# Four edits of a four-layer gated cross-attention stack: a later start of the key blocks, block transposes in the last attention, table sets asked for in advance, and a weight load moved behind a read back

## The chip, the cores and the metric

The kernel runs on 1 core of a Trainium2 chip, in one launch. The metric is the time of an execution on the device in microseconds. The times given for a kernel are the median of its runs. One further execution is taken by the hardware profiler; its own time stands beside its span, and the span is what the profile divides up.

## The reference

x has shape (2, 512, 128), the context (2, 77, 128). Four layers are run one after the other, each of an attention to the context and a feed-forward, both behind a layer norm of x and a gate:

```python
x = x + jnp.tanh(g_xattn[0]) * _L0_xattn_ref(_layernorm(x), ctx_1024, ...)   # one head of 128
x = x + jnp.tanh(g_ffn[0]) * _L0_ffn_ref(_layernorm(x), ...)                 # 128 to 512 to 128, fp8 hidden
x = x + jnp.tanh(g_xattn[1]) * _L1_xattn_ref(ctx_1024, ctx_1024, _layernorm(x), ...)   # 16 heads, exp features
x = x + jnp.tanh(g_ffn[1]) * _L1_ffn_ref(_layernorm(x), ...)                 # 8 experts, top 2, F = 512
x = x + jnp.tanh(g_xattn[2]) * _L2_xattn_ref(_layernorm(x), ctx_1024, ...)   # 16 heads, softmax
x = x + jnp.tanh(g_ffn[2]) * _L2_ffn_ref(_layernorm(x), ...)                 # 8 experts, top 1, F = 352
x = x + jnp.tanh(g_xattn[3]) * _L3_xattn_ref(_layernorm(x), ctx_1024, ctx_1024, mask_BxS2_ff1, ...)
x = x + jnp.tanh(g_ffn[3]) * _L3_ffn_ref(_layernorm(x), ...)                 # 8-bit quantised
```

The last attention is linear: queries, keys and values are projected and layer-normed, queries and keys are floored at zero plus 1e-6, then each of the 16 heads (8 columns each) multiplies its query by the head's key-value product and divides by the query's product with the key sums. The projection that follows is called the dense layer here.

## The kernel before

The five engines run five programs of their own, each written out in order, and meet through semaphores. The 1024 tokens are 8 tiles of 128 partitions, 4 for each of the two batches (NT = 8, TPB = 4, B = 2). Each half layer begins with a norm: VectorE takes statistics (L1256, L1259), GpSimd makes 1/sqrt (`rstds`, L373 and L374), VectorE writes y tile by tile (L1265) and counts the semaphore "y" up, TensorE turns y by transposes (L515), ScalarE copies them out as yT (L998). `link` (L1238 on VectorE, L365 on GpSimd) makes an engine wait for its own instruction before it issues the next one. All matmuls are issued by the helper `mm` (L497), and all two-operand VectorE work by `tt` (L1245), so those lines gather many places.

**The key blocks.** The 16-head attentions need the keys spread into a block form, kblk1 and kblk2: the keys repeated along the heads times a mask. GpSimd builds both ahead of time, behind `halves(v2, ...)` and ahead of `norm(2)`: four instructions of 616 columns (L456) and two of 1232 (L460). They read kf and k2T, which ScalarE writes early, and the scores of the first head attention wait for the first four ("kblk").

**The first feed-forward** (`ffn0`) starts when y and yT of norm 1 are done. VectorE casts b2 to half precision first (L1301), then multiplies four value blocks in PSUM with a mask of SBUF (`value_block`, L1331). TensorE interleaves the products that those need with the hidden products; the third one waits for the first mask to have been applied.

**The experts.** SyncE writes y out as token rows, GpSimd fetches each tile of 128 rows by an indirect DMA (L426), TensorE, ScalarE (Silu at L1146) and VectorE compute it, and GpSimd scatters the result rows (L441). Behind the last scatters `results_in` (L333) reads them back in four DMAs of two tiles each, and VectorE adds them to x (L1536, L1541). The down weights of the second expert stage, d2_sb, take the place of the first ones, d1_sb; SyncE loads them (L343) when the last product of the first stage is done, ahead of `results_in(0)`.

**The last attention** (`att3`). bank[1] and bank[2] hold the projected queries; ScalarE scales them (L1190), TensorE turns them, ScalarE writes q3T (L1194), VectorE floors it (`floor`, L1630), TensorE multiplies it with kvb, and VectorE divides (`a3_of`, L1641) into a3, with tokens in the partitions. The dense layer needs a3 with the columns in the partitions, a3T. This kernel gets it by `spread_tile` (L284: each tile is written out eight times under a mask, 1024 columns; three tiles of a batch on VectorE, the fourth on GpSimd) and `regrouped` (L901: for each tile eight matmuls with a constant matrix `regroup` that gather the columns in PSUM). ScalarE copies a3T out (L1198). `dense` (L928) adds the bias by a matmul of one row with 512 columns and then four products. VectorE then takes the variance of o3 (`var3`, L1615, L1618), scales it, adds it to x and takes the next norm's statistics, all of batch 0 ahead of all of batch 1.

ScalarE holds one set of function tables at a time. The program has no load of its own; the build puts one ahead of the first activation that needs another set. The order of functions is Identity, Exp, Tanh, Exp, Silu, Exp, Silu and then functions of any set.

## Time and profile before

| | |
|---|---|
| median of 3 runs | 432.98 us (432.27 to 433.0) |
| profiled execution, its time | 433.19 us |
| its span | 431.4 us |
| busy in the span: TensorE | 307.7 us (71%) |
| busy: VectorE | 256.8 us (60%) |
| busy: ScalarE | 163.6 us (38%) |
| busy: GpSimd | 163.2 us (38%) |
| chain that ended last, by engine | TensorE 46%, VectorE 27%, issue 8%, DMA 8%, GpSimd 6%, ScalarE 5% |

In the rows PE is TensorE's matmuls and PEld its weight loads, DVE is VectorE, ACT ScalarE, POOL GpSimd, SPq the queue of SyncE. Times are microseconds from the start of the span. "Idle before" with a name behind an arrow says how long the engine stood and what ended it. L12 is line 12 of the kernel. A tile in the common scratch area is called arena in the rows, whatever its name in the code. Four-byte matmuls appear as two instructions each, transposes as one. The clock granted to TensorE is given as a share of 2.4 GHz, 0.50 being 1.2 GHz.

### The profile page before, as it was taken

Reading aid. Unit: us, or ns where it says so; the run is one execution under the profiler, and the core shown is the slowest. Engines: PE = TensorE matmul, PEld = TensorE weight load, DVE = VectorE, ACT = ScalarE, POOL = GpSimd, SP = SyncE. Lnnn points to the kernel's source line nnn. Section 1 sums busy time; section 2 is a strip of 40 time slices with the busy share of each in tenths; the row PEclk is TensorE's granted clock in tenths of the full one; section 3 lists DMA queues with packets and bytes.
Section 4 is the critical chain, followed back from the end, with each engine's and each line's share of the span. In section 5 each row is a group of like instructions: output and inputs, shape, how many; then the busy total and the mean of one; then the engine's idle time right before and its main releaser. Section 6 shows DMA issues by size and latency. Waiting matters only on the chain.

```text
span 431.4 us, 6318 instructions
## 1 busy us (share of the span) xinstructions
PE 307.7 (71%) x2053; PEld 218.2 (51%) x2053; DVE 256.8 (60%) x748; ACT 163.6 (38%) x362; POOL 163.2 (38%) x185
## 2 busy tenths in 40 slices
PE   3961948998752979999941999773598915697443
PEld 2541424776641456666741467663376714596212
DVE  2579283999576244454327699856133335766886
ACT  2420512888310434444410388720354502200162
POOL 1448050333312247666321434430557623722202
PEclk9995766999855899999995699955699975699565
DMA  8993000000030002112142000000211220000001
GB/s 272 436 424 134 2 0 0 2 2 3 9 89 12 26 19 51 44 43 44 31 165 99 0 2 2 2 24 24 38 30 51 52 67 0 0 2 1 0 2 49
DMA packets 12691, 24.29 MB, mean 56 GB/s; under 512 B 1714, under 2 KB 9908, under 8 KB 11892
## 3 DMA queue, kind: packets, MB, share of 16 engines
q1 hardware_dynamic: 10228, 18.90, 11.9%
q0 software_dynamic: 2432, 4.99, 4.9%
q8 instruction: 18, 0.29, 0.3%
q14 instruction: 13, 0.11, 0.1%
HBM read 19.29 MB, written 4.59 MB: 55 GB/s over the span
## 4 chain that ended last, share of the span: by engine, by line
PE 46%; DVE 27%; issue 8%; DMA 8%; POOL 6%; ACT 5%; SPq 0%; DVEq 0%; POOLq 0%; ACTq 0%
PE bank L497 37%; DVE arena L1245 5%; DVE mx L1351 4%; DVE y L1265 4%; DMA arena<-token_rows,row_from 3%; PE bank L515 3%; PE bank L823 3%; POOL result_rows L441 2%; DVE stats L1256 2%; DMA result_rows<-arena,row_to 2%; POOL arena L426 2%; DMA x<-x_in 2%; PE bank L684 1%; ACT yT L998 1%; DMA arena<-result_rows 1%
## 5 line engine op out<-in xcount | busy, mean ns | idle before, releaser
L1245 DVE TENSOR_TENSOR arena<-arena,bank 128x512 f32<-128x512 f32 (+1 forms) x38 | 23.6, 621 | 53.2 <-PE bank L497 52.2
L515 PE MATMUL bank<-pack_a_sb,y 128*128 128x128 f32 x64 | 17.3, 416 | 51.7 <-DVE y L1265 49.6
L426 POOL DMA_INDIRECT arena<-token_rows,row_from x38 | 37.0, 974 | 38.6 <-DVE row_from L1484 27.6
L405 POOL TENSOR_TENSOR arena<-arena 128x512 f16<-128x512 f32 (+1 forms) x32 | 28.6, 916 | 60.7 <-ACT arena L1096 60.7
L441 POOL DMA_INDIRECT result_rows<-arena,row_to x38 | 37.6, 990 | 32.6 <-DVE arena L1512 27.6
L497 PE MATMUL bank<-kblk,arena 128*128 128x385 f32 (+3 forms) x112 | 41.8, 519 | 1.6 <-ACT arena L1065 0.9
L497 PE MATMUL bank<-u_sb,arena 128*128 (+1 forms) x108 | 40.0, 482 | 3.2 <-DVE arena L1737 3.2
L998 ACT ACTIVATE yT<-bank 128x512 f32<-128x512 f32 x16 | 9.6, 598 | 81.5 <-PE bank L515 81.5
L515 PEld LDWEIGHTS bank<-pack_a_sb,y 128*128 128x128 f32 x64 | 11.3, 184 | 57.3 <-issue 41.3
L497 PE MATMUL bank<-g_sb,arena 128*128 x76 | 37.3, 573 | 2.0 <-ACT arena L1140 1.8
L497 PE MATMUL bank<-d_sb,arena 128*128 (+1 forms) x274 | 37.1, 276 | 1.5 <-DVE arena L1512 1.4
L497 PEld LDWEIGHTS bank<-d_sb,arena 128*128 128x128 f32 (+1 forms) x274 | 33.6, 192 | 2.3 <-issue 2.3
L1146 ACT ACTIVATE arena<-bank 128x512 f32<-128x512 f32 (+1 forms) x38 | 20.7, 544 | 36.6 <-PE bank L497 36.6
L1351 DVE TENSOR_REDUCE mx<-bank 128x5 f32<-128x385 f32 (+1 forms) x48 | 27.7, 576 | 10.6 <-PE bank L497 10.3
L1265 DVE TENSOR_SCALAR y<-x,mv,rstd 128x128 f32<-128x128 f32 x64 | 28.4, 507 | 5.3 <-POOL rstd L374 5.3
L497 PEld LDWEIGHTS bank<-kblk,arena 128*128 128x128 f32 x112 | 21.6, 212 | 16.3 <-issue 13.6
L1245 DVE TENSOR_TENSOR arena<-bank,mx 128x385 f32<-128x385 f32 (+1 forms) x48 | 28.1, 585 | 1.6
L373 POOL TENSOR_TENSOR rstd<-mv,eps 128x4 f32<-128x4 f32 x16 | 3.2, 203 | 68.1 <-DVE mv L1259 68.1
L1512 DVE COPY arena<-bank 128x128 f32<-128x128 f32 x38 | 11.1, 292 | 29.8 <-PE bank L497 29.8
L1081 ACT ACTIVATE arena<-arena 128x385 f32<-128x385 f32 (+1 forms) x48 | 25.9, 545 | 5.8 <-DVE arena L1245 5.0
L497 PEld LDWEIGHTS bank<-u_sb,arena 128*128 128x128 f32 (+1 forms) x108 | 18.4, 182 | 19.0 <-issue 12.1
L1091 ACT ACTIVATE arena<-bank 128x512 f16<-128x512 f32 (+1 forms) x48 | 24.9, 519 | 1.9 <-PE bank L684 1.7
(266 smaller groups left out, 624.2 us busy)
## 6 DMA issues: line engine op xcount, KB each, us to landing
g_sb<-gate SPq DMA_DIRECT2D x1, 2048.0 KB, 16.2
u_sb<-up SPq DMA_DIRECT2D x1, 2048.0 KB, 19.7
d_sb<-down SPq DMA_DIRECT2D x1, 2048.0 KB, 23.9
token_rows<-y SPq DMA_DIRECT2D x6, 256.0 KB, 2.3
d_sb<-down SPq DMA_DIRECT2D x1, 1536.0 KB, 8.4
g_sb<-gate SPq DMA_DIRECT2D x1, 1408.0 KB, 26.7
u_sb<-up SPq DMA_DIRECT2D x1, 1408.0 KB, 29.6
pack_d_sb<-pack_d SPq DMA_DIRECT2D x1, 1175.0 KB, 11.1
```

Of the source, the lines that this page charges most:

```text
L405: pool.tensor_tensor(prT[:, t % 2, 1, c0 * P:c1 * P], prF[:, c0 * P:c1 * P], prT[:, t % 2, 0, c0 * P:c1 * P], ALU.subtract)\
L426: pool.indirect_dma_start(xsl[:, s % XR, :], None, token_rows[k], row_of(row_from, s))\
L441: pool.indirect_dma_start(result_rows[k], row_of(row_to, s), ysl[:, s % YR, :], None)\
L497: return pe.matmul(o, lhsT=l, rhs=r, start=start, stop=stop, skip_group_check=True)
L515: ins = pe.transpose(ps[:, t * P:t * P + P], y[:, TPB * b + t, :], ident)
L998: act.activation(yT[:, b, :], bank[yT_bank(l)][:, :], ACT.Copy).then_inc(sem("yT"), 1)
L1081: act.activation(pr[:, t % 2, h0 * CTX:h1 * CTX], sh[:, h0:h1, :] .rearrange("p h k -> p (h k)"), ACT.Exp, scale=scale).then_inc(sem("pr"), 1)
L1091: act.activation(prT[:, t % 2, 0, c0 * P:c1 * P], bank[2 + j][:, 0:(c1 - c0) * P], ACT.Copy)\
L1146: act.activation(sg[:, odd, 0:F], bank[4 + 2 * odd][:, 0:F], ACT.Silu).then_inc(sem("sg"), 1)
L1245: return dve.tensor_tensor(o, a, b, op)
L1265: dve.tensor_scalar(y[:, t, :], xs[l][:, t, :], mv[:, t, 0:1], rstd[:, t:t + 1], ALU.subtract, ALU.mult).then_inc(sem("y"), 1)
L1351: link(dve.tensor_reduce(mx[:, t % 2, h0:h1], s_ps, AX.X, ALU.max))
```

## The change

1. GpSimd waits for all 16 y tiles of norms 0 and 1 ahead of the key blocks.
2. The last attention has its a3 turned by VectorE's block transposes (32 by 32) and four TensorE transposes for each batch. `spread_tile`, the regroup matrix, its 0.5 MB load and its 64 matmuls are gone. a3 is written in another order of columns, its products go to banks 5, 6 and 7, 0, and the dense layer of batch 0 no longer waits for a3 of batch 1.
3. Four activations of one column are added for ScalarE, each of a function of the set that comes next: at the start (Exp), ahead of the tiles of either expert stage (Silu), and behind the last tile of the first one (Exp).
4. SyncE loads the second down weights behind `results_in(0)` instead of ahead of it.

```diff
@@ gpsimd
             halves(v2, v2s, "v2", B)
+            pool.wait_ge(sem("y"), 2 * NT)
             for g in range(2):
                 pool.wait_ge(sem("kf"), g + 1)
...
                     gated_bias(6, "beta", 3)
-                    for b in range(B):
-                        pool.wait_ge(sem("a3"), b + 1)
-                        if b:
-                            pool.wait_ge(sem("spread_used"), TPB)
-                        spread_tile(pool, b, TPB - 1).then_inc(sem("spread_last"), 1)
@@ sync
-            sp.dma_start(regroup[:, :], regroup_in).then_inc(sem("regroup_in"), 16)
...
             tokens_out(0)
+            results_in(0, TILES1)
             sp.wait_ge(sem("moe_down"), TILES1)
             sp.dma_start(d2_sb, down2).then_inc(sem("d2_in"), 16)
-            results_in(0, TILES1)
             tokens_out(1)
@@ tensor, att3
-                    if b == 1:
-                        regrouped(0, 0)
-                        pe.wait_ge(sem("q3"), B)
                     pe.wait_ge(sem("q3T"), b + 1)
                     for t in range(TPB):
-                        ins = mm(bank[A3_BANK[b] + t // 2][:, (t % 2) * 256:(t % 2) * 256 + D + HEADS],
+                        ins = mm(bank[A3_BANK[b][t // 2]][:, (t % 2) * 256:(t % 2) * 256 + D + HEADS],
                                  q3T[:, b, t * P:t * P + P], kvb[:, b, :])
                     ins.then_inc(sem("a3_ps"), 1)
+                def regrouped(b):
+                    pe.wait_ge(sem("a3"), b + 1)
+                    turned = bank[3 + b][:, :].rearrange("p (h i j k r) -> p i r k j h", h=HEADS, i=2, j=2, k=4)
+                    for i in range(2):
+                        for r in range(2):
+                            ins = pe.transpose(turned[:, i, r, :, :, :], aR[:, b, i, r * D:r * D + D], ident)
+                    ins.then_inc(sem("a3T_ps"), 1)
                 def dense(b):
-                    pe.wait_ge(sem("a3"), B)
...
-                for t in range(1, TPB):
-                    regrouped(0, t)
-                regrouped(1, 0)
+                regrouped(0)
                 dense(0)
-                for t in range(1, TPB):
-                    regrouped(1, t)
+                regrouped(1)
                 dense(1)
@@ scalar
+            def table_set(i, func):
+                act.activation(tableset[:, i:i + 1], eps5[:, 0:1], func)
...
                     prep3_kv_in()
+                table_set(1 + k, ACT.Silu)
...
                 if k == 0:
+                    table_set(3, ACT.Exp)
                     prep3()
...
-                    act.wait_ge(sem("spread_used"), TPB * (b + 1))
+                    act.wait_ge(sem("a3T_ps"), b + 1)
                     act.activation(a3T[:, b, :], bank[3 + b][:, :], ACT.Copy).then_inc(sem("a3T"), 1)
...
+            act.wait_ge(sem("pool_k"), 3)
+            table_set(0, ACT.Exp)
             prep0()
@@ vector, att3
-                        ins = tt(a3[:, i, :].rearrange("p (h e) -> p h e", h=HEADS),
+                        ins = tt(a3[:, 2 * b + t // 2, :, t % 2, :].rearrange("p e h -> p h e"),
                                  pairs[t // 2][:, t % 2, 0:D].rearrange("p (h e) -> p h e", h=HEADS),
                                  over(z3[:, i, :], HD), ALU.mult)
+                    link(ins)
+                    for i in range(2):
+                        ins = dve.transpose(aR[:, b, i, :].rearrange("p (r e) -> p e r", e=HD),
+                                            a3[:, 2 * b + i, :, :, :].rearrange("p e j h -> p e (j h)"))
                     ins.then_inc(sem("a3"), 1)
-                    dve.wait_ge(sem("a3"), b + 1)
                 a3_of(0)
-                for t in range(TPB - 1):
-                    spread_tile(dve, 0, t).then_inc(sem("spread"), 1)
-                    if t == 0:
-                        floor(1)
+                floor(1)
                 a3_of(1)
-                for t in range(TPB - 1):
-                    dve.wait_ge(sem("spread_used"), t + 1)
-                    spread_tile(dve, 1, t).then_inc(sem("spread"), 1)
```

## Rows read from the trace of the kernel before

**Rows 1.** Chain of waits, the first feed-forward: start, us, what.

```profile
42.81 11.60 PE bank L497 x72
```

**Rows 2.** Instructions of y (ns min/median/max), then time lines of GpSimd and VectorE.

```profile
L1265 DVE TENSOR_SCALAR y<-x,mv,rstd x4: 334/380/10019, 31.4 to 41.9; 128x128 f32<-128x128 f32 x4
...
31.40 10.88 DVE L1265 TENSOR_SCALAR y<-x,mv,rstd 128x128 f32<-128x128 f32 x4 [0.41 <-POOL rstd L374]
42.20 0.22 DVE L1301 CAST b2q<-rows 128x128 f16<-128x128 f32 x1
...
31.82 0.72 POOL L414 TENSOR_TENSOR v2s<-arena,v2s 77x288 f16<-77x288 f32 x1
32.51 4.75 POOL L456 TENSOR_TENSOR kblk<-arena,pack_c_sb 128x616 f32<-128x616 f32 x4
37.22 4.46 POOL L460 TENSOR_TENSOR kblk<-arena,pack_c_sb 128x1232 f32<-128x1232 f32 x2
```

**Rows 3.** VectorE's helper line in the second head attention, and one GpSimd pair there.

```profile
L1245 DVE TENSOR_TENSOR arena<-bank,mx x24: 557/557/641, 242.1 to 277.1; 128x385 f32<-128x385 f32 x16, 128x462 f32<-128x462 f32 x8
L1245 DVE TENSOR_TENSOR arena<-bank,arena x8: 680/680/692, 249.4 to 280.7; 128x512 f16<-128x512 f32 x8
...
250.12 1.79 POOL L405 TENSOR_TENSOR arena<-arena 128x512 f16<-128x512 f32 x2 [7.34 <-ACT arena L1096]
```

**Rows 4.** Behind the expert stages: the weight load on SyncE's queue, and the chain.

```profile
219.31 0.62 SPq L343 DMA_DIRECT2D d_sb<-down  x1
...
219.89 6.26 DMA result_rows<-arena,row_to
226.22 2.68 DMA arena<-result_rows
...
348.54 2.24 DMA result_rows<-arena,row_to
```

**Rows 5.** ScalarE's time line at two table changes, and VectorE's beside the first.

```profile
242.82 1.28 ACT L1081 ACT_TABLE_LOAD   x1 [3.45 <-DVE arena L1245]
244.12 1.59 ACT L1081 ACTIVATE arena<-arena 128x462 f32<-128x462 f32 x3
...
308.29 0.46 ACT L1146 ACTIVATE arena<-bank 128x352 f32<-128x352 f32 x1 [0.41 <-PE bank L497]
...
244.59 0.56 DVE L1245 TENSOR_TENSOR arena<-bank,mx 128x385 f32<-128x385 f32 x1
```

**Rows 6.** The last attention: one piece of the chain, then lines of VectorE and TensorE.

```profile
374.16 22.01 PE bank L497 x156
...
370.96 0.29 DVE L1646 TENSOR_SCALAR z<-bank 128x32 f32<-128x32 f32 x2 [0.28 <-PE bank L497]
...
371.87 0.88 DVE L1245 TENSOR_TENSOR arena<-bank,z 128x128 f32<-128x128 f32 x4
...
374.23 1.28 DVE L1630 TENSOR_SCALAR arena<-arena 128x512 f32<-128x512 f32 x1
...
388.69 0.89 DVE L1615 BATCH_NORM_STATS2 stq<-bank 128x6 f32<-128x128 f32 x4 [3.73 <-PE bank L497]
...
393.75 0.38 DVE L1259 BATCH_NORM_AGGREGATE mv<-stats 128x2 f32<-128x6 f32 x4
...
357.94 1.15 PE L515 MATMUL bank<-pack_a_sb,y 128*128 128x128 f32 x4 [10.01 <-DVE y L1265]
365.41 2.08 PE L497 MATMUL bank<-pack_d_sb,yT 128*128 128x128 f32 x8 [0.69 <-ACT yT L998]
377.73 1.64 PE L497 MATMUL bank<-kvb,arena 128*128 128x144 f32 x8
386.45 1.12 PE L497 MATMUL bank<-rows,pack_d_sb 1*128 1x512 f32 x2
387.50 1.16 PE L497 MATMUL bank<-pack_d_sb,arena 128*128 128x128 f32 x8
```

**Rows 7.** Two microseconds of the last attention: busy time per engine, TensorE's granted clock.

```profile
378.00:380.00 2.00, 2.00 (x16) 2.00 (x16) 1.97 (x5) 0.00 (x0) 0.00 (x0) 0.82 0.00 0
```

More of the change, by code:

```diff
@@ L69, with build @@
 ROW_AT, ROW_LEN = layout(ROWS)
-def build(nc, x_in, packs, rows_in, gate1, up1, down1, gate2, up2, down2, sel_in, regroup_in, token_rows, result_rows,
+def build(nc, x_in, packs, rows_in, gate1, up1, down1, gate2, up2, down2, sel_in, token_rows, result_rows,
           out):
@@ L117, in build @@
         eps5 = sb("eps5", [P, NT])
+        tableset = sb("tableset", [P, 4])
         eps6 = sb("eps6", [P, NT])
@@ L246, in build @@
         z3 = sb("z3", [P, NT, HEADS])
-        a3 = region([P, NT, D])
+        a3 = region([P, 2 * B, HD, 2, HEADS])
         a3T = region([P, B, S])
@@ L257, in build @@
         at[0] = prep3_at
-        spread = region([P, TPB, HD, HEADS, 8])
-        regroup = sb("regroup_sb", [P, HD * P])
+        aR = region([P, B, 2, 2 * D])
         f1qT, f2qT = (u1_sb[:, E1 - 1, F1 // 2 * i:F1 // 2 * i + F1 // 2].bitcast(BF16)
@@ L280, in build @@
         block = ctx.enter_context(nc.Block())
-        A3_BANK = (5, 1)
-        def spread_tile(eng, b, t):
-            return eng.tensor_tensor(spread[:, t, :, :, :],
-                                     a3[:, TPB * b + t, :].rearrange("p (h e) -> p e h", h=HEADS).unsqueeze(3)
-                                     .to_broadcast([P, HD, HEADS, 8]),
-                                     w("mask16").unsqueeze(1).unsqueeze(1).to_broadcast([P, HD, HEADS, 8]),
-                                     ALU.mult)
+        A3_BANK = (5, 6), (7, 0)
         def yT_bank(l):
@@ L896, in att3 @@
                     ins.then_inc(sem("q3_ps"), 1)
-                pe.wait_ge(sem("regroup_in"), 16)
-                def regrouped(b, t):
-                    if t < TPB - 1:
-                        pe.wait_ge(sem("spread"), (TPB - 1) * b + t + 1)
-                    else:
-                        pe.wait_ge(sem("spread_last"), b + 1)
-                    rows_ps = bank[3 + b][:, :].rearrange("p (h t a) -> p t h a", h=HEADS, t=TPB)
-                    for e in range(HD):
-                        ins = mm(rows_ps[:, t, :, :], regroup[:, e * P:e * P + P], spread[:, t, e, :, :],
-                                 start=t == 0 and e == 0, stop=t == TPB - 1 and e == HD - 1)
-                    ins.then_inc(sem("spread_used"), 1)
                 pe.wait_ge(sem("kvb"), 1)
@@ L1642, in a3_of @@
                     dve.wait_ge(sem("a3_ps"), b + 1)
-                    pairs = [bank[A3_BANK[b] + j][:, :].rearrange("p (t c) -> p t c", t=2) for j in range(2)]
+                    pairs = [bank[j][:, :].rearrange("p (t c) -> p t c", t=2) for j in A3_BANK[b]]
                     for j in range(2):
@@ L1850 @@
     arrays["down2"] = by_hidden(a["L2_ffn_down_w"])
-    arrays["regroup"] = np.ascontiguousarray(
-        ((p[:, None, None] % 16 == p[None, None, :] // HD) & (np.arange(HD)[None, :, None] == p[None, None, :] % HD))
-        .astype(np.float32).reshape(P, HD * P))
     nc = bacc.Bacc("TRN2", target_bir_lowering=False, num_devices=1)
@@ L1865 @@
     build(nc, dram["x_in"], {n: dram[n] for n in PACKS}, dram["rows_in"], dram["gate1"], dram["up1"],
-          dram["down1"], dram["gate2"], dram["up2"], dram["down2"], dram["sel"], dram["regroup"], token_rows, result_rows, out)
+          dram["down1"], dram["gate2"], dram["up2"], dram["down2"], dram["sel"], token_rows, result_rows, out)
     return run_bass_kernel_spmd(nc, [arrays], core_ids=[0]).results[0]["out"]
```

## Prediction

> **What bounds the kernel now.** No engine is full for the whole span, so I read first the chain of waits, which follows the end back from wait to wait, then the time lines of the engines around the four places that the diff touches. Just ahead of the first feed-forward's long piece [rows 1] stands a group that is out of all proportion: four VectorE writes of y in 10.88 us. The list of that tile's instructions says why: equal writes, 334 ns at the least, 10,019 ns at the most [rows 2]. Then the stretch behind the first expert stage: a scatter of 6.26 us, the read back of the results behind it [rows 4]. Then the last attention: 22.01 us in one piece of TensorE work [rows 6]. And last the table loads of ScalarE and what stands right behind them [rows 5].
>
> **Part 1, the new wait of GpSimd for all sixteen y tiles.** GpSimd ended its last cast work at 31.82 + 0.72 = 32.54, and from 32.51 on it built the key blocks without a gap: 4 in 4.75 us, 2 in 4.46 us, so until 41.68 [rows 2]. VectorE's second y write of batch 1 stood through all of it, and the rest of the batch was out at 42.28 (the group that starts at 31.40 lasts 10.88) [rows 2]. So the stall ends 0.60 after GpSimd's last block. With the wait, GpSimd stops at 32.54, the writes are out at 32.54 + 0.60 = 33.14, and the gain is 42.28 - 33.14 = 9.1 us. TensorE's chain behind it (72 matmuls from 42.81 [rows 1]) needs only yT, weights that are long there and ScalarE, so all of it moves up.
> The nine microseconds of key blocks do not vanish: they run from 33.2 to 42.4. Their readers are the scores of the first head attention, which stand behind the whole first feed-forward (its piece from 42.81 lasts 11.6 us [rows 1]) and the norm after it, and they move up by 9.1 only. Behind the waiting GpSimd instruction stand the key blocks, then the norm's eps additions, whose input comes after the whole feed-forward. Nobody else waits.
> What VectorE does beside the blocks now is one cast of b2 and the masks of the value blocks. The cast started at 42.20, 0.08 before the last y write was out [rows 2], while GpSimd can only start after the semaphore of that write; so the cast comes first. The value masks read PSUM and one SBUF operand. In the second head attention 24 subtractions of that kind ran with GpSimd pairs of 1.79 us among them, and none took over 641 ns for the widest form, with a median of 557 [rows 3]: not one was held. I cost both at nothing. The Trainium skill, SBUF — State Buffer, section "Who interferes with whom", says that the port pair of the two engines is a lock held for a whole instruction, that issue order decides who waits, and that a VectorE instruction with a single SBUF input outside the two-port modes stays clear of it. By that rule the sum stays as it is if the cast is first, and a cast that came second would stand behind GpSimd; that is rival A below.
>
> **Part 2, the second down weights behind the read back.** SyncE issued the 1.5 MB load at 219.31. The last scatter, issued at 219.89, took 6.26 us to land, and the read back could only be issued behind it, at 226.22 [rows 4]. The last scatter of the other expert stage, with no load beside it, landed in 2.24 [rows 4]. Same kind, same size: gain 6.26 - 2.24 = 4.0 us. Where the stall goes: VectorE had finished all its side work long before, so the x updates follow the landing. The load is now issued behind the four reads and is first used in the second expert stage, with the whole second head attention between. Bound from the other side: the load now overlaps the landing of the later reads. The first is the one waited for, the later ones are consumed in turn, so I take nothing, and 2 us (half the gain) for the bad end.
>
> **Part 3, tables in advance.** Four tiny activations are added, each where ScalarE idles, and four loads of 1.28 us move. The Silu load of the second expert stage is hidden now: the first Silu still waited 0.41 for TensorE after it [rows 5]. The one at the first expert stage and the very first one likewise end before what their engine's consumers wait for. The Exp load of the second head attention (242.82) does come after its wait and holds three Exp until 244.12 [rows 5]. But the third subtraction of VectorE, which the third Exp needs, starts only at 244.59 and takes 0.56 [rows 5], so the third Exp (the three take 1.59 together) ends at about the same time with or without it, and VectorE itself is not delayed. Gain 0, at most 1.28. The Trainium skill, ScalarE: Activation LUTs, section "What ACT_TABLE_LOAD costs", gives a switch as about 2.66 us, of which about 1.38 is a drain. Here the first Exp begins 1.30 after the load's start [rows 5]; by the page's figure the upper end would be 2.7 us, an estimate.
>
> **Part 4, the last attention.** Removed: per batch 4 spreads (3 on VectorE, 1 on GpSimd) and 32 small matmuls that turn a3; added: per batch 2 block transposes on VectorE and 4 transposes on TensorE. Before, from the first spread to the variances of batch 1 TensorE was the chain, 22.01 us [rows 6]. The new chain, with the old clock times up to the end of a3 of batch 0 (371.87 + 0.88 = 372.75) [rows 6]:
> Two block transposes of 128x256. No row shows this operation. The nearest are VectorE passes of 128 columns in 334 ns [rows 2] and of 512 in 680 ns [rows 3]; 256 columns lie between, I take 0.4 each, low 0.33, high 1.36 (half the rate of the 512). They end at 373.6. The floor of q3T of batch 1 waits for ScalarE until 374.23, and took 1.28 with GpSimd's additions beside it [rows 6]. I take half, 0.65, so 374.9. The a3 products at half clock, 1.64 [rows 6]: 376.55. VectorE turns them as it did for batch 0, 370.96 to 372.75 = 1.79, plus 0.04 and 0.8: 379.2. Meanwhile TensorE: 4 transposes at half clock 1.15 [rows 6], 377.7. ScalarE's copy of a3T is hidden under the bias row, 1.12 at full clock [rows 6]. The clock rose in 378 to 380 (mean 0.82) [rows 7] after TensorE had been busy from 374.16. In the new chain it is busy without much of a gap from 374.9, so I let the bias row take 1.7, to 379.4, and the four products of the dense layer 1.2 (1.16 at full clock [rows 6]), to 380.6. The variances of batch 0 start there: VectorE has been free since 379.2. From them to the end of the statistics it took 388.69 to 393.75 + 0.38, 5.44 us [rows 6], so VectorE reaches batch 1 at 386.1. TensorE is ready for it earlier: 380.6 + 1.15 + 1.12 + 1.16 = 384.0. So the bound of this stage changes: from TensorE to VectorE's own order. Batch 1 began at 374.16 + 22.01 = 396.17 before; the gain is 396.2 - 386.1 = 10.1 us. Low end of the gain 8.5 (transposes at 1.36 cost 1.0, the clock costs the rest), high end 11.5 (floor at nothing, full clock throughout). The 0.5 MB load of the regroup matrix goes too; it lay in the opening burst and nobody waited.
>
> **The sum.** 9.1 + 4.0 + 0 + 10.1 = 23.2 us. The profiled execution took 433.19 us around a span of 431.4, so 433.19 - 23.2 = 410.0. The median of the runs shown is 0.2 lower, 432.98. Forecast 409.9.
>
> **The rivals.**
> A, VectorE is caught behind the key blocks after all (the cast comes second, or the value masks are held as y was). For: y was held through six instructions without one hand-over [rows 2]. Against: the cast's early start, and the subtractions beside GpSimd [rows 3]. Price: the cast and first value mask end at 33.2 + 9.2 + 0.7 = 43.1 (the mask priced as the 680 ns form [rows 3]), while TensorE needs that mask for its third value block, some five eighths into the 11.6 us piece [rows 1], 33.7 + 7.2 = 40.9. So 2.2 us late: 412.1. Chance 0.12.
> B, the clock stays at half through the last attention, since TensorE has little to do there. For: still 0.82 on the mean of 378 to 380, with TensorE full before [rows 7]. Price: bias row 2.0 and dense 2.08 (the slow form of eight passes [rows 6]) give 381.8 in place of 380.6: 411.1. Chance 0.08.
> C, the weight load disturbs the read back: 2 us, 411.9. Chance 0.07.
> D, the Exp table's 1.28 us are worth their full length, because the chain enters head attention through ScalarE: 408.6. Chance 0.07.
> E, slower than before. The block transpose is the only operation with no row. Its four instances lie nearly in series; the gain of 23.2 is gone when each costs 0.4 + 23.2 / 4 = 6.2 us, and at 7 us each the time is 409.9 + 4 x 6.6 = 436.3. Against: this is nine times a 512-column pass. Chance 0.01.
> F, a part does not do what it says: the y stall has another cause than the key blocks (9.1 lost, 419.0). For: the stalled write was issued about when the earlier GpSimd cast work ran. Against: its end is 0.08 after the last block's end. Chance 0.03.
> The sum as worked out has 0.62.
>
> **How the numbers follow.** The main case alone, with the ends of its parts (gain of part 4 from 8.5 to 11.5, a microsecond more or less from where the clock steps fall), spans 407.5 to 412.5. The range takes in A to D and pairs of them: 406.0 to 414.5. A change under 0.2% (0.9 us), about what a measurement of this kernel can tell, needs all of the gain to be lost. Faster 0.98, same 0.01, slower 0.01.
>
> **What would show it.** Right: y writes of 0.3 us with key blocks behind them; cast and value masks at about 0.2 and 0.7 beside running key blocks; last scatter near 2.3 us, first x update about 4 us sooner after it; table loads in idle stretches with no shift of the first subtraction; a last attention whose variances of batch 1 start right behind the statistics of batch 0, with TensorE idle ahead. Wrong: a VectorE instruction of several us in 33 to 43, a read back of over 4 us, block transposes over 1 us, or variances of batch 0 that start after 382 minus the 13.1 us gained ahead.

## The result, and the profile after

| | before | after |
|---|---|---|
| median of 4 runs of each on one chip | 432.99 us | 409.68 us (407.41 to 410.73) |
| ratio, after to before | | 0.944, 95% interval 0.9376 to 0.9504 |
| profiled execution, its time | 433.19 us | 410.73 us |
| its span | 431.4 us | 408.9 us |
| busy: TensorE | 307.7 us | 297.3 us |
| busy: VectorE | 256.8 us | 240.2 us |

The changed kernel is faster by 23.3 us in the medians, 22.5 us between the two profiled executions. The forecast was 409.9. To see whether its terms hold, I set the same events of both traces side by side and took the shift of each; the last column is what each stretch added to it.

| event | before | after | shift | added |
|---|---|---|---|---|
| y writes of batch 0 of norm 1 out | 31.00 | 30.44 | 0.56 | 0.56 |
| y writes of batch 1 out | 42.28 | 32.59 | 9.69 | 9.13 |
| last scatter of the first expert stage issued | 219.89 | 209.86 | 10.03 | 0.34 |
| read back issued | 226.22 | 213.28 | 12.94 | 2.91 |
| first x update | 228.93 | 215.84 | 13.09 | 0.15 |
| first maximum of the second head attention | 241.43 | 228.35 | 13.08 | 0.0 |
| denominators (z) of the last attention, batch 0 | 370.96 | 357.31 | 13.65 | 0.57 |
| variances of batch 0 | 388.69 | 368.25 | 20.44 | 6.79 |
| variances of batch 1 | 396.19 | 373.67 | 22.52 | 2.08 |

The terms of the forecast were 9.1, 4.0, 0 and 10.1. Measured they are 9.13, 2.91, 0 and 8.87: 20.9 where 23.2 stood. Another 1.6 us came from stretches that the sum did not have (0.56, 0.34, 0.15 and 0.57). So the total agrees in part by luck: two misses were made up by shifts that nobody forecast. The first of them, 0.56, is no effect of an edit that the runs could show: the y writes of batch 0 were out at 31.00 in the one trace of the kernel before, and in the eleven other traces here, of kernels with and without each part of the change, anywhere from 28.23 to 30.44.

**The y stall**, in the changed kernel: the list of the tile's instructions, then the time lines of VectorE and GpSimd (they answer to [rows 2]).

```profile
L1248 DVE TENSOR_SCALAR y<-x,mv,rstd x8: 315/343/885, 29.4 to 32.3; 128x128 f32<-128x128 f32 x8
```
```profile
30.84 1.75 DVE L1248 TENSOR_SCALAR y<-x,mv,rstd 128x128 f32<-128x128 f32 x4 [0.41 <-POOL rstd L365]
32.51 0.22 DVE L1284 CAST b2q<-rows 128x128 f16<-128x128 f32 x1
35.44 0.69 DVE L1228 TENSOR_TENSOR vb<-bank,pack_c_sb 128x510 f16<-128x510 f32 x1 [2.72 <-PE bank L484]
...
31.27 0.72 POOL L405 TENSOR_TENSOR v2s<-arena,v2s 77x288 f16<-77x288 f32 x1
32.67 4.75 POOL L448 TENSOR_TENSOR kblk<-arena,pack_c_sb 128x616 f32<-128x616 f32 x4 [0.68 <-DVE y L1248]
37.38 4.47 POOL L452 TENSOR_TENSOR kblk<-arena,pack_c_sb 128x1232 f32<-128x1232 f32 x2
```

The four writes of batch 1 take 1.75 us in place of 10.88, and the blocks stand behind them. The cast of b2 came at 32.51, ahead of the first block at 32.67. The value masks (vb) run beside the blocks at 0.69 us, and TensorE, not GpSimd, is what they waited for. One write still took 885 ns, while GpSimd did its cast work for v2 (the subtraction starts at 31.27).

**Behind the first expert stage** (answers to [rows 4]): SyncE's queue, then the chain of waits.

```profile
213.28 1.90 SPq L330 DMA_DIRECT2D arena<-result_rows  x4
215.22 0.63 SPq L335 DMA_DIRECT2D d_sb<-down  x1
```
```profile
209.86 3.34 DMA result_rows<-arena,row_to
...
213.28 2.53 DMA arena<-result_rows
```

The load is issued 1.94 us behind the first read, as the edit says, but the last scatter landed in 3.34 us and not in 2.24. No down weight load was under way then, so something else makes up the difference. The first read took 2.53 us, against 2.68 before, and VectorE's later x updates carry no wait for a DMA: the load does not disturb the read back.

**The tables** (answer to [rows 5]): ScalarE at the end of the first expert stage and at the start of the second head attention.

```profile
206.95 1.28 ACT L971 ACT_TABLE_LOAD   x1
208.25 0.20 ACT L971 ACTIVATE tableset<-eps 128x1 f32<-128x1 f32 x1
...
229.75 0.59 ACT L1060 ACTIVATE arena<-arena 128x462 f32<-128x462 f32 x1 [3.47 <-DVE arena L1228]
230.82 0.52 ACT L1060 ACTIVATE arena<-arena 128x385 f32<-128x385 f32 x1 [0.47 <-DVE arena L1228]
232.10 0.52 ACT L1060 ACTIVATE arena<-arena 128x385 f32<-128x385 f32 x1 [0.76 <-DVE arena L1228]
```

The load moved to where ScalarE idled. The three Exp now begin each as soon as VectorE has subtracted, and wait for it in between. They end 4.27 us behind the first maximum (228.35 to 232.62); in the kernel before it was 4.28 (241.43 to 244.12 + 1.59). From the first to the fourth maximum it is 4.66 us, and was 4.65: the load was hidden.

**The last attention** (answers to [rows 6] and [rows 7]): VectorE, TensorE, and TensorE's busy time and granted clock (the share behind the busy time) by stretches.

```profile
357.31 0.29 DVE L1629 TENSOR_SCALAR z<-bank 128x32 f32<-128x32 f32 x2 [0.28 <-PE bank L484]
...
358.22 1.06 DVE L1228 TENSOR_TENSOR arena<-bank,z 128x128 f32<-128x128 f32 x4
359.32 1.12 DVE L1639 STREAM_TRANSPOSE arena<-arena 128x256 f32<-128x256 f32 x2
360.58 0.43 DVE L1613 TENSOR_SCALAR arena<-arena 128x512 f32<-128x512 f32 x1
...
365.37 1.10 DVE L1639 STREAM_TRANSPOSE arena<-arena 128x256 f32<-128x256 f32 x2
368.25 0.89 DVE L1598 BATCH_NORM_STATS2 stq<-bank 128x6 f32<-128x128 f32 x4 [1.78 <-PE bank L484]
...
373.67 0.86 DVE L1598 BATCH_NORM_STATS2 stq<-bank 128x6 f32<-128x128 f32 x4
```
```profile
361.07 2.29 PE L484 MATMUL bank<-kvb,arena 128*128 128x144 f32 x8 [1.34 <-DVE arena L1613]
363.15 1.06 PE L904 MATMUL bank<-pack_a_sb,arena 128*128 128x128 f32 x4
364.14 2.07 PE L484 MATMUL bank<-rows,pack_d_sb 1*128 1x512 f32 x2
366.14 2.07 PE L484 MATMUL bank<-pack_d_sb,arena 128*128 128x128 f32 x8
```
```profile
356.00:360.00 4.00, 2.36 (x12) 0.82 0.00 0
...
361.00:369.00 8.00, 7.93 (x27) 0.50 0.00 0
369.00:374.00 5.00, 4.07 (x11) 0.50 0.00 0
```

From 361.07 to the end of batch 0's dense products TensorE has no gap, and its clock is at half (1.2 GHz) all the same. The variances of batch 1 carry no wait: VectorE comes to them straight from batch 0, 5.42 us behind it.

### The profile page after: what moved, and what is told of

Read it like the earlier page. It is cut to its first block, busy times and chain, and to the rows that moved or that the text cites. A ratio compares the mean times of both kernels' runs of the same rounds, so it can differ in the third digit from the quotient of the medians.

```text
span 408.9 us, 6074 instructions
## 1 busy us (share of the span) xinstructions
PE 297.3 (73%) x1932; PEld 206.5 (50%) x1933; DVE 240.2 (59%) x746; ACT 164.4 (40%) x366; POOL 158.0 (39%) x183
## 4 chain that ended last, share of the span: by engine, by line
PE 48%; DVE 25%; issue 8%; DMA 7%; POOL 7%; ACT 5%; SPq 0%; DVEq 0%; POOLq 0%; ACTq 0%
PE bank L484 38%; DVE arena L1228 5%; DVE mx L1334 3%; DMA arena<-token_rows,row_from 3%; PE bank L502 3%; PE bank L810 3%; POOL result_rows L432 2%; DVE stats L1239 2%; PE bank L671 2%; POOL arena L417 2%; DVE y L1248 2%; DMA x<-x_in 2%; DMA result_rows<-arena,row_to 1%; ACT yT L977 1%; POOL rstd L365 1%
## 5 line engine op out<-in xcount | busy, mean ns | idle before, releaser
L1334 DVE TENSOR_REDUCE mx<-bank 128x5 f32<-128x385 f32 (+1 forms) x48 | 27.7, 576 | 10.6 <-PE bank L484 10.3
L1120 ACT ACTIVATE arena<-bank 128x128 f32<-128x128 f32 x38 | 10.5, 277 | 35.7 <-PE bank L794 35.7
## 6 DMA issues: line engine op xcount, KB each, us to landing
d_sb<-down SPq DMA_DIRECT2D x1, 2048.0 KB, 23.2
```

What stands on the lines that cost most here:

```text
L1334: link(dve.tensor_reduce(mx[:, t % 2, h0:h1], s_ps, AX.X, ALU.max))
```

## The experiments

"The kernel before" of each ratio ran on the same chip as the experiment. no_y_wait, load_first, no_tables and old_attention were run together (median of the kernel before 434.86 us there); after_again, keep_busy, bias_and_cast and blocks_with_gaps too (434.02), and so were the last two (433.90).

| kernel | median, us | ratio to before, 95% interval | span profiled |
|---|---|---|---|
| no_y_wait | 418.93 | 0.9628, 0.9555 to 0.9701 | 418.6 |
| load_first | 414.09 | 0.9529, 0.9448 to 0.961 | 412.6 |
| no_tables | 410.91 | 0.9439, 0.9372 to 0.9507 | 409.6 |
| old_attention | 421.22 | 0.9697, 0.9634 to 0.976 | 418.5 |
| after_again (the changed kernel) | 411.39 | 0.9491, 0.9446 to 0.9536 | 409.2 |
| keep_busy | 407.79 | 0.9407, 0.9364 to 0.9451 | 408.0 |
| bias_and_cast | 409.66 | 0.9439, 0.9398 to 0.9481 | 407.9 |
| blocks_with_gaps | 415.27 | 0.9572, 0.9523 to 0.962 | 414.0 |
| cast_and_busy | 406.87 | 0.9384, 0.934 to 0.9428 | 404.5 |
| cast_busy_bias | 407.08 | 0.939, 0.9343 to 0.9436 | 409.2 |

The first four each undo one part of the change. no_tables serves the other three as the changed kernel on their chip, since no trace shows the part that it lacks to be worth anything, as told below. The intervals are wide: the changed kernel itself stands at 0.944 in one measurement and at 0.9491 in the other, 2.2 us apart. So the sizes of the parts are taken from the traces, and the times stand beside them.

### no_y_wait: GpSimd's wait taken out

```diff
-            pool.wait_ge(sem("y"), 2 * NT)
```

> The changed kernel without GpSimd's wait for the y tiles; everything else as changed. Theory 1 (the nine microseconds of key blocks hold VectorE's second y write, and nothing else of the stage depends on them): the stall is back, one y write of about 10 us, the y tiles of batch 1 done about 9.1 us later than in the changed kernel, and the execution 9.1 us slower, about 418.8 us. Theory 2 (part of the gain in that stage came from something else, as the whole shift at that point was 9.7 us): the y tiles come back by less than 9 us, or the execution by less than 8 us.

VectorE's line and GpSimd's in this kernel:

```profile
30.73 10.88 DVE L1247 TENSOR_SCALAR y<-x,mv,rstd 128x128 f32<-128x128 f32 x4 [0.41 <-POOL rstd L365]
...
31.84 4.75 POOL L447 TENSOR_TENSOR kblk<-arena,pack_c_sb 128x616 f32<-128x616 f32 x4
```

The stall is back with its 10.88 us, 9.13 more than in the changed kernel, as Theory 1 has it. The time is 8.0 us above no_tables in the medians, 9.0 in the spans. The 8.0 alone, with these intervals, would not tell 9.1 from Theory 2's "less than 8"; the write in the trace does. The wait is what the 9.1 us came from.

### blocks_with_gaps: no wait for y, but each block awaited before the next is issued

```diff
-            pool.wait_ge(sem("y"), 2 * NT)
...
-                                       over(w("mask16"), CTX), ALU.mult).then_inc(sem("kblk"), 1)
+                                             over(w("mask16"), CTX), ALU.mult)
+                    ins.then_inc(sem("kblk"), 1)
+                    pool.wait_ge(sem("kblk"), 2 * g + b + 1)
```

> The changed kernel without the wait for the y tiles, but with a semaphore of its own behind each of GpSimd's six key blocks, so that none is issued before the one ahead is done. Theory 1 (the y write is held through all blocks because each is issued right behind the last, with no moment at which VectorE can take its turn): VectorE gets its turn at each gap, one y write waits for one block, and the y tiles of batch 1 end after two or three blocks, some 3 to 4 us later than in the changed kernel and 5 to 6 us sooner than without the wait. Theory 2 (the hold lasts as long as GpSimd has such work, gaps or not): the 10 us write is back in full.

The y tile's list, then VectorE and GpSimd:

```profile
L1250 DVE TENSOR_SCALAR y<-x,mv,rstd x8: 314/382/2070, 28.4 to 33.6; 128x128 f32<-128x128 f32 x8
```
```profile
29.92 5.00 DVE L1250 TENSOR_SCALAR y<-x,mv,rstd 128x128 f32<-128x128 f32 x4 [0.42 <-POOL rstd L365]
...
31.03 5.12 POOL L447 TENSOR_TENSOR kblk<-arena,pack_c_sb 128x616 f32<-128x616 f32 x4
```

Back to back, four blocks took 4.75 us and let nothing through; with a gap of about 0.1 us behind each, they took 5.12 and VectorE got its turn: the longest write is 2.07 us and not 10.0. The group of four writes takes 5.00 us, 3.25 more than in the changed kernel and 5.88 less than without gaps, as Theory 1 has it; the median is 3.9 us above after_again's. So in these traces GpSimd's instructions held a VectorE write as long as they followed on each other, and a short gap handed over. The Trainium skill, SBUF — State Buffer, section "Who interferes with whom", says that where the two engines contend for their shared ports, whoever issues first has them for its whole instruction. The rows agree on the full block, and add that it went on through six instructions that followed on each other.

### load_first: the second down weights ahead of the read back again

```diff
-            results_in(0, TILES1)
             sp.wait_ge(sem("moe_down"), TILES1)
             sp.dma_start(d2_sb, down2).then_inc(sem("d2_in"), 16)
+            results_in(0, TILES1)
```

> The changed kernel with the second down weights loaded ahead of the read back, as before. Theory 1 (the last scatter queues behind the load): the last scatter lands in about 6.3 us where the changed kernel has 3.3, and the time rises by 2.9 to 3.1 us, to about 412.7 us. The changed kernel's 3.3 us, against 2.2 for its other scatters, is then a price of that place that has nothing to do with the load. Theory 2 (the 3.3 us is an accident of one execution): the scatter is again 6.3 here, but other kernels that load behind the read back show 2.3.

The chain in this kernel:

```profile
210.11 6.19 DMA result_rows<-arena,row_to
216.38 2.75 DMA arena<-result_rows
```

The last scatter takes 6.19 us again, and the time is 3.2 us above no_tables (spans 3.0). The two ratios' intervals overlap, so it is the scatter in the trace that shows the cause. With the load behind the read back it landed, from execution to execution of the kernels here, in 3.34, 2.56, 3.39, 3.44, 3.89, 3.76, 3.81, 2.48, 4.16 and 2.23 us. So the load cost 2.0 to 4.0 us of the 6.2, and the 2.24 from the other expert stage was the low end of a scatter here, not its usual length. The last scatter of that other stage landed in 2.22 to 2.25 us in all twelve traces, so the spread belongs to the place behind the first stage. What lengthens it to 3.3 us or more in seven of the ten executions is open.

### no_tables: the four early activations taken out

```diff
-                table_set(1 + k, ACT.Silu)
...
-                    table_set(3, ACT.Exp)
...
-            act.wait_ge(sem("pool_k"), 3)
-            table_set(0, ACT.Exp)
```

> The changed kernel without the four added activations; the build puts the table loads ahead of the first activation of each new set again. Theory 1 (every load was hidden or led to nothing): same time within 0.3 us, the load of the second head attention again 1.28 us behind its wait, and VectorE's first subtractions of the second tile at the same distance from the first tile's. Theory 2: the Exp load is worth up to 1.28 us, and the first load, which in the changed kernel runs ahead of the first inputs, is worth part of the 1.2 us by which the norm's second half started sooner there: up to 2 us slower, about 411.5 us.

ScalarE, then VectorE, at the start of the second head attention:

```profile
229.57 1.28 ACT L1060 ACT_TABLE_LOAD   x1 [3.45 <-DVE arena L1224]
230.86 1.41 ACT L1060 ACTIVATE arena<-arena 128x462 f32<-128x462 f32 x3
...
228.18 0.64 DVE L1330 TENSOR_REDUCE mx<-bank 128x6 f32<-128x462 f32 x1 [3.31 <-PE bank L484]
...
232.59 0.63 DVE L1330 TENSOR_REDUCE mx<-bank 128x6 f32<-128x462 f32 x1
```

The load is back behind its wait. In this trace the second and third maxima came sooner (TensorE's twelve matmuls of the scores took 6.35 us, and 7.28 in the changed kernel's first trace), so the three Exp follow the load without a pause and end at 232.27, 4.09 us behind the first maximum. Execution to execution this stretch differs, so the fair comparison is a trace with the same early scores and the load moved ahead. no_y_wait is one (VectorE's first maximum, ScalarE's third Exp):

```profile
237.08 0.64 DVE L1333 TENSOR_REDUCE mx<-bank 128x6 f32<-128x462 f32 x1 [3.31 <-PE bank L483]
...
240.61 0.52 ACT L1059 ACTIVATE arena<-arena 128x385 f32<-128x385 f32 x1 [0.54 <-DVE arena L1227]
```

There the third Exp ends 4.05 us behind the first maximum, and the fourth maximum starts 4.43 us behind the first, against 4.41 in no_tables. So the load's 1.28 us were hidden in either case. The very first load is back on ScalarE's way too (its first copy starts at 7.44, in after_again at 6.25), and y of norm 1's batch 0 is out at 28.88, in after_again at 29.07: nothing was left of it. The ratios, 0.9439 here and 0.944 and 0.9491 for the changed kernel, show no gain from the early loads either, though a microsecond could hide in their intervals. The Trainium skill, ScalarE: Activation LUTs, section "What ACT_TABLE_LOAD costs", puts about 1.38 us of drain on top of the load's 1.28; here the first Exp starts 1.29 us behind the load's start, so no drain is seen.

### old_attention: the kernel before with the other three parts

```diff
+            pool.wait_ge(sem("y"), 2 * NT)
...
+            results_in(0, TILES1)
             sp.wait_ge(sem("moe_down"), TILES1)
             sp.dma_start(d2_sb, down2).then_inc(sem("d2_in"), 16)
-            results_in(0, TILES1)
```

(and the four early activations; the last attention and its regroup load are those of before)

> The kernel before with the other three parts (the wait, the tables, the load behind the read back) and its own last attention: spreads and 64 regroup matmuls. Theory 1: the last attention's batch 1 starts its variances 8.9 us later than in the changed kernel, measured from the first division of batch 0, so about 418.6 us. Theory 2 (removing the 0.5 MB regroup load also frees the opening burst, and gives the 1.2 us by which x landed sooner in the changed kernel): x lands 1.2 us later here too, and the time is about 419.1 us or more.

VectorE's line at the variances of batch 0, batch 1:

```profile
375.89 0.89 DVE L1625 BATCH_NORM_STATS2 stq<-bank 128x6 f32<-128x128 f32 x4 [3.96 <-PE bank L499]
...
383.38 0.89 DVE L1625 BATCH_NORM_STATS2 stq<-bank 128x6 f32<-128x128 f32 x4 [2.06 <-PE bank L499]
```

z stands at 358.38 in this trace, so variances of batch 1 come 25.0 us behind it, nearly as in the kernel before (25.23); the changed kernel takes 16.36, and no_tables, whose a3 products of batch 0 ran at half clock as they did here, 16.00. So the new form is worth 8.9 to 9.0 us. The time is 10.3 us above no_tables, the span 8.9. The y writes of batch 0 were out at 28.80, though this kernel loads the regroup matrix: Theory 2, that the load's absence had brought x in sooner, is not borne out. TensorE's clock was at half (0.50) from 364 to 366 here, and full (1.00) from 368 to 380, in the midst of the regroup matmuls that the new form lacks.

### keep_busy: TensorE never idle long in the last attention

Transposes of the identity, whose result nobody reads, are put into TensorE's waits of the last attention, 21 in all: 2 and 7 before and behind the two batches' turning of y, 4 ahead of either wait for q3T, 4 behind the a3 products of batch 0.

```diff
+                def idle_work(n):
+                    for _ in range(n):
+                        pe.transpose(bank[4][:, 0:P], ident, ident)
...
                     ins.then_inc(sem("a3_ps"), 1)
+                    if b == 0:
+                        idle_work(4)
```

> The changed kernel with transposes of the identity into a bank that nobody reads, put into the waits of TensorE in the last attention. Theory 1 (the last attention is longer than the 380.6 of the prediction's working only because TensorE is granted half its clock there): the clock is at full before the products of batch 1; the a3 products take 1.25 us and not 2.29, the bias row 1.1 and not 2.07, the dense products 1.16 and not 2.07, and the variances of batch 0 start about 2.8 us sooner after the first division; the time falls by 2.5 to 3 us (0.993 of the changed kernel). Theory 2 (waits on other engines, not the clock, set that chain): under 0.5 us, or slower by what the added transposes are late.

> The changed kernel once more, beside the three that follow, so that they can be compared on one chip. Both theories: a ratio to the kernel before within half a per cent of 0.944. Its trace is a further sample of what changes from execution to execution: where the second half of x lands, how long the last scatter takes, where TensorE's clock stands in the last attention.

VectorE's z and variances of batch 1 and TensorE's groups in keep_busy, then TensorE's busy time and granted clock by stretches, here and in after_again:

```profile
359.79 0.29 DVE L1644 TENSOR_SCALAR z<-bank 128x32 f32<-128x32 f32 x2 [1.77 <-PE bank L484]
...
372.78 0.86 DVE L1613 BATCH_NORM_STATS2 stq<-bank 128x6 f32<-128x128 f32 x4
```
```profile
363.21 1.25 PE L484 MATMUL bank<-kvb,arena 128*128 128x144 f32 x8 [1.48 <-DVE arena L1628]
364.29 0.60 PE L919 MATMUL bank<-pack_a_sb,arena 128*128 128x128 f32 x4
364.82 1.12 PE L484 MATMUL bank<-rows,pack_d_sb 1*128 1x512 f32 x2
365.87 1.16 PE L484 MATMUL bank<-pack_d_sb,arena 128*128 128x128 f32 x8
```
```profile
356.00:360.00 4.00, 3.52 (x16) 0.50 0.00 0
360.00:364.00 4.00, 2.52 (x17) 0.88 0.00 0
364.00:368.00 4.00, 3.40 (x21) 1.00 0.02 4
```
```profile
360.00:364.00 4.00, 1.93 (x13) 0.93 0.00 0
364.00:368.00 4.00, 4.00 (x12) 0.50 0.00 0
```

More work for TensorE, and less time: the same four groups take 3.82 us (363.21 to 367.03) in place of 7.14 (361.07 to 368.21). Variances of batch 1 come 12.99 us behind z, against 14.94 in after_again and 16.36 in the first trace of the same kernel. The median is 3.6 us lower, a little more than Theory 1's 2.5 to 3; the two intervals just touch (0.9451 and 0.9446). z itself comes later when the a3 products of batch 0 run at half clock, as they did in keep_busy and in after_again. Counted from the first variances of the queries (batch 0) of the last attention to the last ones of its dense layer, it is 22.60 us in keep_busy, and 25.03 to 26.11 in the six traces with the changed kernel's last attention. So 2.4 to 3.5 us of the 3.6 stand in this stage. In each of the seven profiled executions with the new attention and without such filling (the changed kernel twice, and five experiments), the clock stood at 0.50 over the dense products.

### bias_and_cast: v2's halving behind the wait for y, the dense bias in TensorE's waits

```diff
-            halves(v2, v2s, "v2", B)
-
             pool.wait_ge(sem("y"), 2 * NT)
+            halves(v2, v2s, "v2", B)
...
+                def bias_row(b, half):
+                    mm(bank[1 + b][:, 256 * half:256 * half + 256], ones[0:1, :],
+                       along(row("db")[0:1, :], TPB // 2), stop=False)
```

> The changed kernel with two moves: the bias row of batch 0 of the dense layer is issued in two halves in two waits of TensorE ahead of the turned a3, and GpSimd's two cast instructions of v2 come behind its wait for the y tiles. Theory 1: the bias row's 2.07 us leave the chain of the last attention except for what ScalarE's copy takes there, so the variances of batch 0 start 1.2 us sooner, and the y writes of norm 1 need 1.1 us and not 1.75 (0.65 gained): 1.9 us together, 0.995 of the changed kernel. Theory 2: the stage is bound by VectorE's order, and what TensorE gains is spent waiting: only the 0.65 us of the y writes.

This kernel leaves the dense bias out of the first two tiles of each batch; its instructions are as many and as long. The y tile's list:

```profile
L1257 DVE TENSOR_SCALAR y<-x,mv,rstd x8: 314/339/345, 28.2 to 30.5; 128x128 f32<-128x128 f32 x8
```

No write is above 345 ns, and the group is 0.63 us shorter (1.11 in place of 1.74). So it was GpSimd's cast work for v2 that held the 885 ns write (both of its instructions were moved, so which of them is not told apart). Then VectorE's variances of batch 1:

```profile
372.68 0.86 DVE L1607 BATCH_NORM_STATS2 stq<-bank 128x6 f32<-128x128 f32 x4
```

They stand 14.85 behind z, with every matmul from z on at a clock of 0.50. In no_y_wait, no_tables and blocks_with_gaps, which have the bias row in its old place and that same clock from z on, it is 16.00 each time. So at half clock the early bias row is worth 1.15 us, as Theory 1 has it (1.2), and the two moves together 1.8. The comparison with after_again (14.94) misleads: its clock had been up until 364.

### cast_and_busy, cast_busy_bias: the better parts together

cast_and_busy is keep_busy with v2's halving behind the wait. cast_busy_bias has that, both bias rows in halves as above (complete here), and 8 of the 21 filling transposes fewer: the 4 behind the a3 products of batch 0 and the 4 ahead of the wait for q3T of batch 1.

```diff
@@ gpsimd, both
-            halves(v2, v2s, "v2", B)
             pool.wait_ge(sem("y"), 2 * NT)
+            halves(v2, v2s, "v2", B)
@@ tensor, cast_busy_bias
+                    mm(bank[1 + b][:, 256 * half:256 * half + 256], ones[0:1, :],
+                       along(row("db")[0:1, :], TPB // 2), start=half == 0, stop=False)
```

> Changed kernel plus two things: GpSimd's halving of v2 (cast and subtraction) stands behind the wait for the y tiles instead of ahead of it, and TensorE fills its waits in the last attention with transposes of the identity that nobody reads, as in keep_busy. Theory 1 (VectorE's longest y write of 885 ns was held by that cast and subtraction; nothing of the rest waits for v2's halves): the y group of norm 1 falls from 1.75 to 1.1 us, 0.6 us less, on top of keep_busy's 3.6 us: about 4.2 us below the changed kernel, ratio to the kernel before about 0.939. From the z write of the last attention to the variances of its batch 1 it is 13.0 us as in keep_busy. Rival: the cast, now in front of the key blocks, delays the first key blocks, and the first head attention's scores wait for them: no gain over keep_busy, ratio 0.941.

> cast_and_busy, with the dense bias row of batch 0 split in two halves issued in TensorE's waits ahead of the a3 products of batch 1, and both bias rows of batch 1 behind the regrouping of a3, where TensorE waits for the copy to a3T. Theory 1 (the bias row of 1.1 us at full clock stands on the chain z to variances of batch 0): variances of batch 0 come 1.1 us sooner, and since VectorE's own work is what binds batch 1, those come under 0.5 us sooner. Time within 0.5 us of cast_and_busy, if faster then by 0.3 to 0.5 us. Rival (TensorE binds batch 1 as well): 1 us faster or more than cast_and_busy.

TensorE's busy time and granted clock, cast_and_busy first, then cast_busy_bias:

```profile
360.00:364.00 4.00, 3.47 (x22) 1.00 0.02 4
```
```profile
364.00:368.00 4.00, 3.31 (x16) 0.50 0.00 0
```

cast_and_busy has the full clock, y writes of at most 346 ns and variances of batch 1 at 13.01 behind z, as forecast. Its ratio, 0.9384 (at most 0.9428), lies clear of after_again's 0.9491 (at least 0.9446): about 1.1%, or 4.6 us, below it, and the lowest median here. Against the changed kernel's first measurement (0.944, from 0.9376) it is 0.6%, and the intervals overlap. Its gain stands in its trace: 0.63 us in the y writes, and 21.11 us from the first variances of the queries to the last ones of the dense layer, where the changed kernel takes 25.03 or 25.43. cast_busy_bias has a median 0.2 us higher, but its profiled execution, with less filling, fell back to 0.50 and needed 15.11 us from z. That execution took 411.02 us (its scatter, too, was the longest, 4.16); four of its other five took 406.67 to 407.14, one 409.21. The changed kernel's first trace had nearly the same clocks (full for the a3 products of batch 0, half for all groups from those of batch 1 on) and needed 16.36 us, so the early bias rows gave about 1.2 us at half clock here too. What they are worth at full clock wasn't settled. Theory 1's argument was wrong as well: VectorE reaches batch 1 at a fixed distance behind batch 0 (5.42, 5.36 and 5.42 us in the changed kernel, keep_busy and this one), so what brings batch 0 forward brings batch 1 forward as much, and not by "under 0.5 us".

## Why the prediction was right, and where it was not

**Part 1, right in mechanism and size.** 9.1 forecast, 9.13 in the traces. The cast came first, the value masks were not held, the blocks' readers never waited. Rivals A and F fell with these. That the writes are out 0.60 behind the last cast work of GpSimd came out as well (31.99 to 32.59). Left on the table by me: the 0.6 us of that very cast work, which bias_and_cast took.

**Part 2, right in mechanism, the term mis-sized.** "6.26 - 2.24 = 4.0" took the floor from one scatter of the other stage. Measured 2.91, since the scatter landed in 3.34; load_first gave 3.2. One row was taken for the usual length of something that spreads from 2.2 to 4.2. Rival C, a disturbed read back, did not happen (2.53 us).

**Part 3, right as far as the traces can tell.** 0 forecast, and the stretch behind the Exp load is as long with the load in it as without (4.65 and 4.66 us, 4.41 and 4.43). Rival D fell.

**Part 4, the mechanism right, its size off by 1.2 us.** The step that failed is "I let the bias row take 1.7 ... and the four products of the dense layer 1.2". With the 13.65 us gained ahead added, the new chain ran so:

| step | forecast | measured, plus 13.65 |
|---|---|---|
| a3 of batch 0 done | 372.75 | 372.93 |
| its block transposes done | 373.6 | 374.09 |
| floor done | 374.9 | 374.66 |
| a3 products of batch 1 done | 376.55 | 377.01 |
| bias row done | 379.4 | 379.86 |
| dense products done, batch 0 | 380.6 | 381.86 |
| variances of batch 0 | 380.6 | 381.90 |
| variances of batch 1 | 386.1 | 387.32 |

A block transpose took 0.56 us where I put 0.4, within the bounds, and the floor 0.43 where I put 0.65, so by the floor's end nothing was lost. The a3 products took 2.29 us and not 1.64: I had read 1.64 as their slow form, but it was a mixture, the slow form is 2.29 and the fast one 1.25. That miss was nearly made up by the earlier start and by transposes of 1.06 in place of 1.15, which overlap their neighbours: the bias row started at 377.79 for a forecast 377.7. The 1.2 us are those of the two groups behind it, at half clock: the bias row 2.07 and the dense products 2.07, and not 1.7 and 1.2. Rival B had the right step, with 381.8 for the variances of batch 0, and got a chance of 0.08. What I held against it, that TensorE would be busy almost without a gap from 374.9, was true and did not bring the clock up. That it is the clock and not the number of instructions, keep_busy shows. Why the clock rose under the regroup matmuls of old_attention and of the kernel before, and not under this stream, which was busy 7.93 of 8 us, no run shows. That the bound then passes from TensorE to VectorE's own order came out as forecast (5.42 us between the batches for the forecast 5.44).

**The total.** 23.2 forecast; 22.5 between the profiled executions, of which 20.9 from the four parts. What filled the gap is small and spread out, and that it filled the gap is luck. At the start of the layer stack the y writes were 0.56 us earlier; that is not the regroup load that went, as old_attention keeps that load and was early too. Of the 0.34 before the scatter, 0.28 stand in two fetches of token rows that landed 0.14 us sooner each (2.67 and 2.43 us for 2.81 and 2.57), and of the 0.57 between the second head attention and the last one, 0.22 in a read back (2.38 for 2.60). No edit aims at these; the rest has no cause that I could show.

## What to carry to other kernels

When one engine's instruction is held by another's, look at whether the holder runs back to back: moving it behind a semaphore of the held engine gave the whole stall back here (9.1 us), leaving gaps 5.9 of it, and small casts counted too (0.6). When an edit takes matmuls out of a stage, cost what is left in it at half clock too, by rows whose clock is checked, before counting the gain; if TensorE waits there for others, try filling its waits (3.6 us in the medians here). Take the price of a DMA from several of its kind, and the worth of moving a table load from what its consumer waits for.

## What the runs showed of the hardware

- GpSimd instructions that follow on each other held one VectorE write for 10.0 us; with gaps of about 0.1 us between them the longest was held to 2.07 us.
- VectorE's block transpose of 128x256 four-byte elements took 0.55 to 0.56 us. The Trainium skill, VectorE: DVE Perf Modes, section "The three transpose paths", has 311 ns for 128x128 of two bytes, in blocks of 32 by 32 as used here; per column the one measured here is a little faster (2.2 ns against 2.4).
- TensorE at the same four groups: 7.14 us at a granted clock of 0.50, 3.82 at 1.00, though it was busy 7.93 of 8 us in the slow case. With twenty-one unread transposes more, spread over its waits, it had the full clock (both traces of such kernels); with thirteen it had not (one trace).
- The last scatter of the first expert stage landed in 2.2 to 4.2 us with the same work around it, the last one of the second stage in 2.22 to 2.25 in all twelve traces.
